# Spreading two norm weight rows by a repeating DMA, and the first key weight chunk on ScalarE's queue

## What was changed

The product `rep:0`, its PSUM bank slot and its one-partition buffer go. SyncE instead issues a transfer that reads the two rows once per partition (128 x 1 KB) straight into `qk_w`, between `colv` and the rope tables, and `wplus:0` works on `qk_w` in place. ScalarE no longer issues the small load of the rows; the identity is its first transfer, and the first chunk of `Wk`, until now SyncE's third, is its second.

```diff
-    ... Ka:1 Ka:2 rep:0 K:1 K:2 mean:0 ...
+    ... Ka:1 Ka:2 K:1 K:2 mean:0 ...
 BANKS
-        rep:0 S:7 X:1 C:7 C:1 C:6
+        S:7 X:1 C:7 C:1 C:6
...
             sp.dma_start(xt[:, 1], x[1]).then_inc(l_x[1], 16)
             sp.dma_start(xt[:, 2], x[2]).then_inc(l_x[2], 16)
-            sp.dma_start(Wk[:, 0], wk[:, 0]).then_inc(l_wk[0], 16)
             sp.dma_start(Wk[:, 1], wk[:, 1]).then_inc(l_wk[1], 16)
             sp.dma_start(Wq[:, 0], wq[:, 0]).then_inc(l_wq[0], 16)
             sp.dma_start(colv[:, :], cols).then_inc(l_cols, 16)
+            sp.dma_start(qk_w[:, :, :], wrows.unsqueeze(0).to_broadcast([128, 2, DH])).then_inc(l_wrows, 16)
             sp.dma_start(rope_s[:, :, 1:], rope[:, :, 1:]).then_inc(l_rope, 16)
...
-            def replicate():
-                eng.wait_ge(p_init, 1)
-                eng.wait_ge(l_wrows, 16)
-                bank_free(eng, "rep", 0)
-                nc.tensor.matmul(bank_of("rep", 0)[:, 0:2 * DH], ones[0:1, :], wrows_in[:, :], start=True,
-                                 stop=True).then_inc(pe["rep"], 1)
...
-            eng.dma_start(wrows_in[:, :], wrows.rearrange("(o a) d -> o (a d)", o=1)).then_inc(l_wrows, 16)
             eng.dma_start(identf[:, :], ident).then_inc(l_ident, 16)
+            eng.dma_start(Wk[:, 0], wk[:, 0]).then_inc(l_wk[0], 16)
...
             def weights_plus_one():
-                after_pe(eng, "rep", 0)
-                row = bank_of("rep", 0)
-                nc.vector.tensor_scalar(qk_w[:, 0, :], row[:, 0:DH], 1.0, None, ALU.add)
-                nc.vector.tensor_scalar(qk_w[:, 1, :], row[:, DH:2 * DH], 1.0, DH ** 0.5, ALU.add,
+                eng.wait_ge(l_wrows, 16)
+                nc.vector.tensor_scalar(qk_w[:, 0, :], qk_w[:, 0, :], 1.0, None, ALU.add)
+                nc.vector.tensor_scalar(qk_w[:, 1, :], qk_w[:, 1, :], 1.0, DH ** 0.5, ALU.add,
                                         ALU.mult).then_inc(dv["wplus"], 1)
```

More of the change, by code:

```diff
@@ L49 @@
 PE_ORDER = units("""
-    warm:0 warm:1 warm:2 warm:3 xT:1 warm:4 xT:2 Ka:1 Ka:2 rep:0 K:1 K:2 mean:0 Q:0 var:0 Q:4 V:2 Q:5 aggm:0 kT:2
+    warm:0 warm:1 warm:2 warm:3 xT:1 warm:4 xT:2 Ka:1 Ka:2 K:1 K:2 mean:0 Q:0 var:0 Q:4 V:2 Q:5 aggm:0 kT:2
     Q:1 mean:1 xT:0 V:1 var:1 T:4 K:0 d1:0 Q:7 Q:3 d2:0 T:1 G:1 d2T:0 Q:2 mean:2 kT:0 G:2 var:2 T:7 T:3 Q:6 kT:1 T:5
@@ L212, in build @@
         qT = sb("qT", [128, STEPS, 512])
-        wrows_in = sb("wrows_in", [1, 2 * DH])
         ss, sse, rq = (sb(n, [128, STEPS, G]) for n in ("ss", "sse", "rq"))
@@ L290, in bank_free @@
             was, j = BANKS[b][at - 1]
-            if was == "rep":
-                after_dve(eng, "wplus", 0)
             if was == "xT":
@@ L599, in _ @@
                     turn_x(i)
-                if kind == "rep":
-                    replicate()
                 if kind == "warm":
```

## The program it belongs to

```python
xn = layernorm(x)                                   # x: 2 x 1024 x 256
q, k, v = xn @ Wq.T, xn @ Wk.T, xn @ Wv.T           # 16 query heads, 4 key heads of 128
q = rms_norm(q) * (1 + qn_w)                        # qn_w, kn_w: 128 values each
k = rms_norm(k) * (1 + kn_w)
q = q * cos + rotate_half(q) * sin                  # the same for k
att = softmax(where(0 <= t - s <= 64, q @ k.T * Dh ** -0.5, -inf))
s = (att @ v) @ Wo.T
net = agg of the last token, then 4 steps of thought += gelu(norm(thought) @ d1 + b) @ d2 + b
g = silu(layernorm(xn + sigmoid(xn @ gate_w + gate_b) * (net @ bc_w + bc_b)))
out = x + s * g
```

## Where the time went without the edit

| what | value |
|---|---|
| time, median of 3 runs | 91.89 us (91.62 to 93.38) |
| span of the profiled execution, slowest core (core 4) | 88.0 us |
| spans of cores 0 to 3 | 85.7, 86.0, 85.2, 87.3 us |
| spans of cores 4 to 7 | 88.0, 86.0, 86.5, 86.7 us |
| TensorE busy, core 4 | 81.8 us (93%) |
| VectorE / ScalarE / GpSimd busy, core 4 | 63.7 / 47.1 / 40.9 us |
| HBM read | 9.52 MB |
| issue to landing, `Wk` chunks / rope tables / identity | 5.4 / 8.5 / 3.3 us |

### Profiler output for the unedited kernel

One profiled execution on the slowest core, in us unless ns is written; L12 is line 12 of the kernel. 1 busy time (PEld: TensorE's weight loads), 2 busy tenths in 40 slices (PEclk: granted clock), 3 DMA queues, 4 the chain that ended last, 5 costly groups with the idle time before them and its releaser, 6 DMA issues.

```text
span 88.0 us, 1639 instructions; the slowest of 8 cores (85.2 to 88.0 us)
## 1 busy us (share of the span) xinstructions
PE 81.8 (93%) x488; PEld 55.9 (64%) x488; DVE 63.7 (72%) x160; ACT 47.1 (53%) x189; POOL 40.9 (46%) x71
## 2 busy tenths in 40 slices
PE   5947999999999999999999999999999999999950
PEld 5933245446452437466597997886897776888830
DVE  0350027999999999999999999999892410587950
ACT  2330027675544999264715999899990574202300
POOL 3081006999896769975454074800456000006130
PEclk9996599999999999999999999999999999999999
DMA  1979899999989999510000000000000000000011
GB/s 28 131 236 220 222 335 416 313 354 220 230 309 383 349 296 303 138 40 0 0 7 0 0 0 0 0 7 0 4 0 0 0 0 0 7 4 0 0 59 60
DMA packets 4203, 10.28 MB, mean 117 GB/s; under 512 B 609, under 2 KB 1826, under 8 KB 3938
## 3 DMA queue, kind: packets, MB, share of 16 engines
q1 hardware_dynamic: 4048, 10.11, 39.1%
q10 hardware_dynamic: 146, 0.07, 0.4%
HBM read 9.52 MB, written 0.26 MB: 111 GB/s over the span
## 4 chain that ended last, share of the span: by engine, by line
PE 75%; DVE 12%; DMA 6%; issue 3%; SPq 1%; DVEq 0%
PE bank L531 16%; PE bank L395 11%; PE bank L495 8%; PE bank L520 8%; PE bank L416 6%; DMA Wk<-wk 6%; PE bank L503 5%; PE bank L479 5%; PE net L571 5%; PE net L588 5%; PE bank L405 2%; DVE bank L891 2%; DVE t L882 1%; DVE t L898 1%; DVE sq L924 1%
## 5 line engine op out<-in xcount | busy, mean ns | idle before, releaser
L654 ACT ACTIVATE junk<-bank 128x128 bf16<-128x128 f32 (+1 forms) x44 | 11.5, 277 | 10.7 <-PE bank L416 6.0
L395 PE MATMUL bank<-Wq,xT 128*128 128x512 f32 x32 | 15.2, 603 | 0.0
L531 PE MATMUL bank<-Wo,cT 128*128 128x256 f32 x64 | 14.9, 381 | 0.0
L531 PEld LDWEIGHTS bank<-Wo,cT 128*128 128x128 f32 x64 | 11.8, 190 | 1.9 <-issue 0.4
L776 POOL TENSOR_TENSOR prob<-prob,rinv 128x512 f32<-128x512 f32 x7 | 7.3, 1048 | 10.7 <-DVE rinv L1028 10.4
L674 ACT ACTIVATE prob<-bank,nb 128x128 f32<-128x128 f32 x32 | 11.3, 383 | 0.1
L765 POOL TENSOR_TENSOR t<-t,rq 128x512 f32<-128x512 f32 x8 | 8.3, 1038 | 4.8 <-DVE t L898 4.6
L654 ACT ACTIVATION_READ_ACCUMULATOR junk<-bank 128x1 f32 (+1 forms) x44 | 9.2, 209 | 0.0
L395 PEld LDWEIGHTS bank<-Wq,xT 128*128 128x128 f32 x32 | 5.6, 190 | 5.4 <-issue 5.4
L735 POOL TENSOR_TENSOR rq<-sse,neghalf 128x4 f32<-128x4 f32 x8 | 8.3, 1039 | 0.6
L495 PE MATMUL bank<-kTb,qT 128*128 128x128 f32 x64 | 8.4, 277 | 0.0
(11 more groups left out here) (121 smaller groups left out, 161.8 us busy)
## 6 DMA issues: line engine op xcount, KB each, us to landing
Wq<-wq SPq DMA_DIRECT2D x4, 512.0 KB, 12.7
Wo<-wo SPq DMA_DIRECT2D x4, 512.0 KB, 19.8
d_s<-d1w SPq DMA_DIRECT2D x1, 1024.0 KB, 11.5
d_s<-d2w SPq DMA_DIRECT2D x1, 1024.0 KB, 14.4
Wk<-wk SPq DMA_DIRECT2D x2, 256.0 KB, 5.4
Wv<-wv SPq DMA_DIRECT2D x1, 512.0 KB, 8.1
rows_s<-rows SPq DMA_DIRECT2D x1, 512.0 KB, 18.8
Vb<-Va SPq DMA_DIRECT2D x3, 128.0 KB, 12.4
```

The source lines that it names most:

```text
L395: last = nc.tensor.matmul(dst, xT[:, n, c, :], w[:, c, :], start=(c == 0), stop=(c == DC - 1))
L531: last = nc.tensor.matmul(projected(n), cT[:, slot(CT_SLOTS, s), 128 * h:128 * h + 128], Wo[:, G * j + h, :], start=(s == first_of(n) and ...
L654: last = nc.scalar.activation(junk[rows_, at % 2, 128 * h:128 * h + 128], bank_of(of, i)[rows_, 128 * h:128 * h + 128], ACT.Square, accum_ ...
```

## Measured

Run time went up by 2.1%.

The changed kernel takes 92.81 us (median of 6 runs, 92.45 to 93.73), the kernel before 91.83 us (median of 6, 91.49 to 93.38). The ratio is 1.0208, interval 1.0114 to 1.0302: slower by 1 to 3%.

A forecast was written before the change was run, and what follows sets the result against it. The slowest core (88.0 us) would gain some 2.5 us, leaving core 3, held by its rope tables, as the bound at 87.7 us, up from 87.3. The end moves about -0.3 us: 91.6 us, range 90.5 to 92.7.

The forecast's parts named there:

- What the transfer costs: Ahead of the rope tables: the added 131 KB at 206 GB/s takes 0.6 us of the shared engines.
- The path from the rope tables to the end: Core 3, VectorE held by the tables until 13.43 us, then busy: little of a late start is won back.
- The `Wk` chunk on the other queue: Slowest core, TensorE's wait for the first key weights: chunk lands 0.5 to 1 us earlier, clock stays up, saving 1.7 us.
- the removed product: Spreading product on the slowest core's chain, 0.62 us at the end of its slow stretch; 0.3 us in the sum.
- the sum: Gain of the slowest core: 0.5 + 1.7 + 0.3, some 2.5 us, as far as anything else lets it.
- The slowest core: Core 3 goes from 87.3 to 87.7 us or so and becomes the slowest; the end moves by about -0.3 us.
- The way to the other side: Rope tables over 1 us later on every core, many small packets costing more than their bytes: 92.7 us; slower by over 2% 0.09.

## Review

### Why the prediction was wrong

The main cause of the slower time: the transfer that spreads the norm weights reads one 1 KB row of HBM 128 times, and while it does, the DMA engines of some cores move about 100 GB/s between 7 and 13 us, where the kernel before moved 229 to 328. The rope tables stand behind it in the queue and land late (13.6 to 15.0 us on the mean core in the three profiles with this read, 11.3 to 12.0 in the five without), and VectorE, busy for 9.9 of the 10 us from 20 to 30 us, starts late by as much. With the same transfer reading 128 different addresses, all else equal, the kernel took 90.03 us and the mean core 87.25 us; with the repeated read 92.81 and 88.96 us, measured on two occasions on which the kernel before took 91.72 and 91.83 us. On the occasion of the 90.03 us, the repeated read with the first `Wk` chunk back on SyncE's queue took 92.83 and 88.77 us.

- **What the transfer costs.** This is the step that failed. The prediction priced the added transfer by its bytes, 131 KB at 206 GB/s, 0.6 us of the shared engines and about 0.4 us at the end of core 3. On core 3 the rope tables landed 1.74 us later (15.17 against 13.43 us) and its span grew by 1.8 us; on core 0 the tables started 3.70 us later. That term, 0.4 us on core 3, was too small by more than a factor of four. A rate read from other transfers holds for a transfer that reads as they do. This one read one address again and again, and slowed what was under way beside it as well: mean 1 KB packets of 292 ns on core 0 where 62 had been.
- **The path from the rope tables to the end.** The prediction said that little of a late start would be won back. Right on core 3: +1.75 us at the tables and +1.8 us of span. On core 4 it was -1.02 and -0.9, though there the last chunk of `Wq`, landing at 28.74 us, ended the wait that counted, so the likeness may be luck. The prediction left this second way out: with the repeated read and the first `Wk` chunk back on SyncE's queue, TensorE waited 0.7 to 2.0 us for that chunk on five cores.
- **The `Wk` chunk on the other queue.** The prediction expected it 0.5 to 1 us earlier, a gap closed and the clock kept up, and 2.5 us for the slowest core as far as nothing else stopped it. On that core, core 4, it came about: the key products began 0.53 us earlier, ran at clock 1.00, and ended 3.1 us earlier: 0.5 by the earlier start, 2.0 by the clock, and 0.6 by the removed product, of which the sum had counted only 0.3. Its tables gained 1.02 us and its span 0.9 us, as VectorE now waited for the repeated rows. Over all cores there was no gain: the first key product began at 6.58 us on the mean core against 6.77, and in the two kernels in which the chunk alone was moved at 7.52 and 7.24 us. The second activation tile now shared the engines with the chunk and landed later: its statistics began at 5.2 to 6.1 us on the mean core in the five profiles with the chunk on ScalarE's queue, at 4.4 to 4.8 in the three with it on SyncE's. Where the rows were read repeatedly the moved chunk did bring the first product forward (7.53 us with it on SyncE's queue, 6.58 with it on ScalarE's), and the mean span stayed (88.77 and 88.96 us), as VectorE waited for the rows. Moving the chunk alone, with the row of norm weights out of SyncE's queue, measured +0.2 us in mean span, within its error.
- **The slowest core.** The prediction let core 3 take over at 87.7 us. It looked at the two slowest cores only. Core 0, at 85.7 us among the fastest before, became the slowest at 90.6 us: a slow stretch of the transfers that strikes three or four of the eight cores, each time others, weighs on the maximum of eight.
- **The way to the other side.** It named rope tables more than 1 us late and 92.7 us, close to the 92.81 measured, but on every core and for small packets. They landed more than 1 us late on five of the eight cores, and reading 128 different addresses takes just as many packets of the same size and added nothing to the mean span. So that number came near by another mechanism.

What stays open: why one 1 KB row read 128 times is slow here, while another transfer of every kernel, which reads one 4 KB row 128 times and lands near 30 us, left the rate at 234 to 347 GB/s (24 to 30 us, kernel before); and why the cost against before was 1.3 to 1.5 us of mean span in two measurements and 0.5 (error 0.4) in a third. In the third, on another chip than the one with 1.3 us, the granted clock was lower for all kernels, the one before included; that TensorE's slower pace hides a late VectorE there was only argued.

### What to carry to other kernels

Price a transfer by how its source is read, and look for a zero step in the source pattern: 128 reads of one 1 KB row held the loads behind them up by as much as 5 us here (the rope tables of core 6, at 15.6 us against 10.6), while the same bytes laid out 128 times in HBM cost no measurable time. If a repeating read is needed, try it behind everything that the first stage waits for, a place that no run here tried. A load issued on another queue shares the engines with what was ahead of it, so ask which transfer it delays. When the time is a maximum over cores, ask what the change does to the median core too, not only to the one that is slowest in one profile.

### What was not expected of the hardware

- Repeated reads of one 1 KB row of HBM slow a queue, and the busy share of its engines hardly tells: on core 0 of the changed kernel it fell from 1.05 to 0.77 between 7 and 13 us while the rate fell from 304 to 95 GB/s, and on core 1 with the first `Wk` chunk back on SyncE's queue it was 0.97 at 111 GB/s.
- It strikes cores unevenly. Cores at 90 to 111 GB/s between 7 and 13 us were 0, 3 and 6 in the changed kernel, 1, 3 and 5 with the first `Wk` chunk back on SyncE's queue, and 1, 2, 5 and 6 in a second profile of the changed kernel: never both of the cores 0 and 1, 2 and 3, 4 and 5, or 6 and 7. If cores were struck at random this would still come about once in 13 times, and core 1 of the changed kernel, 218 GB/s in that stretch, had 48 to 75 GB/s for a microsecond of it. The Trainium skill, page "HBM Reference", section "Specifications (TRN2)", says that the two cores of a pair share one HBM domain and its bandwidth. Whether that is what singles out one core of two, no run here shows.
- A 1 KB transfer into a single partition waits for its turn like a large one: 8.99 us from issue to landing behind some 1 MB of loads.
